# Attention with a mixture of experts: maxima moved ahead of queries and keys, scatters redistributed, slot tables of eight

### What does this kernel compute?

```python
xn = layernorm(x)
q, k, v = split_heads(xn @ w_qkv.T + b_qkv)              # 16 heads of 16
attn = softmax(q @ k.T / sqrt(16)) @ v @ w_o.T + b_o
topk_w, topk_ids = top_k(softmax(xn @ gate_w.T), 6)      # 64 experts
topk_w = topk_w / sum(topk_w)
routed = sum over the 6 experts e of topk_w[e] * ((silu(g_e) * u_e) @ w_down[e].T)
shared = (silu(sg) * su) @ ws_down.T
out = x + attn + routed + shared
```

### What does the change do?

The maximum of an odd half-batch, until now issued between the moves of queries and those of keys, is issued ahead of both. GpSimd issues 18 scatters instead of 8 ahead of the query split of batch 3, and 9 instead of 8 ahead of that of batches 4 to 7, so that 22 instead of 36 follow the last split. `ids` and `wcol` become rings of eight, and VectorE's wait for a free slot goes four experts further back. The bias matmul of the values gets 128 contraction rows instead of 33, the added ones zero, with a memset of `bv2` on GpSimd for which ScalarE waits once.

```diff
-    bv2 = sb("bv2", [33, D], f32r)
-    pick = sb("pick", [33, P], f32r)
+    bv2 = sb("bv2", [P, D], f32r)
+    pick = sb("pick", [P, P], f32r)
-    wcol = sb("wcol", [P, 4, 2], f32)
+    wcol = sb("wcol", [P, BODY, 2], f32)
-    ids = sb("ids", [P, 4, 2], i32)
+    ids = sb("ids", [P, BODY, 2], i32)
@@ SyncE, qk_move
                 sp.wait_ge(ready, b + 1)
-                if landed is k_in[s] and b >= 2:
-                    maxima_move(sp, 2 * b - 3)
@@ SyncE, attention
         maxima_move(sp, 0)
-        qk_move(2)
         for b in range(B + 1):
+            if 2 * b + 1 < 2 * B:
+                maxima_move(sp, 2 * b + 1)
+            if b + 2 < B:
+                qk_move(b + 2)
             if 2 * b + 2 < 2 * B:
                 maxima_move(sp, 2 * b + 2)
...
                 sp.dma_start(out_v[:, 2 * b - 2:2 * b, :], base[:, 2 * b - 2:2 * b, :]).then_inc(out_w, 16)
-            if b + 3 < B:
-                qk_move(b + 3)
-            elif 2 * b + 3 < 2 * B:
-                maxima_move(sp, 2 * b + 3)
@@ GpSimd
+        link(pool.memset(raw32(bv2[:, :]), 0.0))
+        pool.sem_inc(bv_set, 1)
...
-        BEFORE_Q, BEFORE_K = 8, 4
+        BEFORE_Q, BEFORE_K = 9, 4
+        first = 0
         for b in range(3, B):
-            first = (BEFORE_Q + BEFORE_K) * (b - 3)
-            scatter(first, BEFORE_Q)
+            before_q = 2 * BEFORE_Q if b == 3 else BEFORE_Q
+            scatter(first, before_q)
             stage_low("q", b)
-            scatter(first + BEFORE_Q, BEFORE_K)
+            scatter(first + before_q, BEFORE_K)
             stage_low("k", b)
-        first = (BEFORE_Q + BEFORE_K) * (B - 3)
+            first += before_q + BEFORE_K
         scatter(first, TILES * K - first)
@@ ScalarE
-        nc.scalar.activation(bv2[:, :], bv[:, :], ACT.Copy).then_inc(bv_hi, 1)
+        sc.wait_ge(bv_set, 1)
+        nc.scalar.activation(bv2[0:33, :], bv[:, :], ACT.Copy).then_inc(bv_hi, 1)
@@ VectorE, weights_of(i, c)
-            wait(y_free, BODY * i + c - 2)
+            wait(y_free, BODY * i + c + 2 - BODY)
```

More of the change, by code:

```diff
@@ L210, in block_kernel @@
     wq_in, w_in0, wo_in, b_in = sem("wqkv_in"), sem("weights_in"), sem("wo_in"), sem("bias_in")
+    bv_set = sem("bias_rows_zeroed")
     wo_hi, wo_lo, top_ok, v_set = sem("wo_high"), sem("wo_low"), sem("largest_ok"), sem("values_padded")
@@ L621, in add @@
             for j in range(2):
-                pool.indirect_dma_start(sums[n], bass.IndirectOffsetOnAxis(ap=ids[:, c % 4, j:j + 1], axis=0),
+                pool.indirect_dma_start(sums[n], bass.IndirectOffsetOnAxis(ap=ids[:, c % BODY, j:j + 1], axis=0),
                                         y[:, c % 4, j, :], None, compute_op=ALU.add).then_inc(added[n], 16)
@@ L1248, in weighted @@
                 nc.scalar.activation(y[:, c % 4, j, :], PB[OT_B[c % 2]][:, j * D:(j + 1) * D],
-                                     ACT.Copy, scale=wcol[:, c % 4, j:j + 1]).then_inc(y_ok, 1)
+                                     ACT.Copy, scale=wcol[:, c % BODY, j:j + 1]).then_inc(y_ok, 1)
         def step(i, c, first=False, last=False, tail=False):
@@ L1648, in weights_of @@
             wait(r_in[s], 16 * (BODY // 4 * i + c // 4) + 16)
-            wait(y_free, BODY * i + c - 2)
-            nc.vector.tensor_copy(ids[:, s, :], xin[:, s, :, C_TOK].bitcast(i32))
+            wait(y_free, BODY * i + c + 2 - BODY)
+            nc.vector.tensor_copy(ids[:, c % BODY, :], xin[:, s, :, C_TOK].bitcast(i32))
             nc.vector.tensor_scalar_add(ecur[:, s:s + 1], ecur[:, s:s + 1], 4.0).then_inc(w_step, 1)
@@ L1656, in weights_of @@
             wait(w_step, 2 * BODY * i + 2 * c + 2)
-            nc.vector.tensor_reduce(wcol[:, s, :], wtmp[:, :, :], AX.X, ALU.add).then_inc(wcol_ok, 1)
+            nc.vector.tensor_reduce(wcol[:, c % BODY, :], wtmp[:, :, :], AX.X, ALU.add).then_inc(wcol_ok, 1)
         def step(i, c, first=False, last=False, tail=False):
```

### Where does the old version spend its time?

The page is one execution under the profiler, slowest core; times in us unless marked ns, Lnnn a source line. Parts: engine busy times, 40 slices in busy tenths (PEclk is TensorE's granted clock), DMA queues, the critical chain, the costliest instruction groups (busy, mean ns, idle before and its releaser), DMA issues.

```text
span 607.0 us, 13334 instructions
## 1 busy us (share of the span) xinstructions
PE 521.5 (86%) x4058; PEld 453.7 (75%) x4058; DVE 446.7 (74%) x1087; ACT 382.7 (63%) x811; POOL 378.8 (62%) x314
## 2 busy tenths in 40 slices
PE   1786988779999999885789999999999999999930
PEld 1576877756666656552689999999999999999920
DVE  5877889756676766662379888888888888889720
ACT  2356222246666756474468888888888888888820
POOL 2268836343776657773047777777767677777760
PEclk9998999798999989897989999999999999999975
DMA  8999994055696677663079999999999999999857
GB/s 275 311 236 290 267 315 161 1 151 94 158 225 148 166 160 195 218 201 133 17 187 242 241 257 251 247 243 251 254 238 257 249 250 246 245 248 241 161 67 138
DMA packets 89758, 124.98 MB, mean 206 GB/s; under 512 B 9661, under 2 KB 65918, under 8 KB 89460
## 3 DMA queue, kind: packets, MB, share of 16 engines
q1 hardware_dynamic: 66404, 92.19, 53.9%
q0 software_dynamic: 23312, 32.26, 29.0%
HBM read 58.99 MB, written 54.79 MB: 187 GB/s over the span
## 4 chain that ended last, share of the span: by engine, by line
PE 32%; DMA 19%; issue 15%; POOL 13%; DVE 9%; ACT 5%; SPq 3%; POOLq 0%; DVEq 0%; ACTq 0%
PE bank L659 9%; DMA out<-y,ids 8%; PE bank L661 7%; PE bank L660 7%; POOL slot_rows L595 6%; DMA sums<-y,ids 5%; POOL out L622 3%; POOL sums L622 3%; SPq L430 3%; DMA QS<-mTs 2%; PE bank L746 1%; PE bank L921 1%; PE bank L762 1%; DMA base<-x 1%; ACT full L1130 1%
## 5 line engine op out<-in xcount | busy, mean ns | idle before, releaser
L622 POOL DMA_INDIRECT out<-y,ids x64 | 105.3, 1646 | 67.7 <-ACT y L1248 35.4
L622 POOL DMA_INDIRECT sums<-y,ids x64 | 101.3, 1582 | 33.7 <-issue 21.9
L595 POOL DMA_INDIRECT slot_rows<-XE,posi x96 | 93.3, 972 | 35.2 <-issue 35.2
L1564 DVE TENSOR_REDUCE mx<-bank 128x2 f32<-128x512 f32 x128 | 84.7, 689 | 36.2 <-PE bank L730 29.2
L1193 ACT ACTIVATE EX<-bank 128x512 f32<-128x512 f32 x128 | 72.1, 601 | 41.1 <-PE bank L746 40.5
L659 PE MATMUL bank<-GH,xTH 128*128 128x352 f32 x256 | 93.6, 366 | 0.8 <-DVE xTL L1341 0.8
L661 PE MATMUL bank<-GH,xTL 128*128 128x352 f32 x256 | 83.0, 324 | 0.0
L660 PE MATMUL bank<-GL,xTH 128*128 128x352 f32 x256 | 82.4, 322 | 0.0
L659 PE MATMUL bank<-DH,aTH 88*128 88x256 f32 x256 | 74.3, 290 | 6.8 <-DVE aTL L1341 6.3
L661 PE MATMUL bank<-DH,aTL 88*128 88x256 f32 x256 | 72.4, 283 | 0.0
L660 PE MATMUL bank<-DL,aTH 88*128 88x256 f32 x256 | 72.3, 283 | 0.0
(11 more groups left out here) (162 smaller groups left out, 1407.0 us busy)
## 6 DMA issues: line engine op xcount, KB each, us to landing
raw<-wgu SPq DMA_DIRECT2D x64, 352.0 KB
slot_rows<-fill SPq DMA_DIRECT2D x64, 272.0 KB, 6.8
xin<-slot_rows SPq DMA_DIRECT2D x64, 272.0 KB, 4.8
raw<-wd SPq DMA_DIRECT2D x64, 176.0 KB
QS<-qhi SPq DMA_DIRECT2D x32, 128.0 KB
KS<-khi SPq DMA_DIRECT2D x32, 128.0 KB
sums<-fill SPq DMA_DIRECT2D x9, 256.0 KB, 5.9
base<-x SPq DMA_DIRECT2D x4, 512.0 KB, 8.9
```

Of the source, the lines that this page charges most:

```text
L595: pool.indirect_dma_start(xs_d, bass.IndirectOffsetOnAxis(ap=posi[:, i:i + 1], axis=0), XE[:, i // K, :], None).then_inc(scat_in, 16)
L622: pool.indirect_dma_start(sums[n], bass.IndirectOffsetOnAxis(ap=ids[:, c % 4, j:j + 1], axis=0), y[:, c % 4, j, :], None, compute_op=ALU.a ...
L1564: nc.vector.tensor_reduce(mx[:, b % 2, :, h], s_bank(n)[:, :] .rearrange("p (j n) -> p j n", j=2), AX.X, ALU.max, negate=True)\
```

### What were the times without the change?

| | |
|---|---|
| time, median of 3 runs | 610.53 us (605.67 to 614.12) |
| profiled execution | 608.62 us, span 607.0 us |
| busy: PE, DVE, ACT, POOL | 521.5, 446.7, 382.7, 378.8 us |

### What was predicted before the run?

TensorE was taken to set the pace in attention and the hand-over to the experts, except where it waits. Gains of 6.9 + 5 + 2 + 1.5 = 15.4 us from 610.5 us gave 595 us, between 588 and 604 us.

### Did it help?

The kernel now needs 1.2% more time.

The kernel became slower: 615.21 us (median of 20 executions, 608.67 to 620.14) against 608.73 us (20 executions, 600.6 to 614.5); the ratio is 1.0125, with a 95% interval of 1.0088 to 1.0163, a loss of 1.25% that is clear of the noise. Ratios are formed from the faster executions of each kernel, so that they can differ from the quotient of two medians. The profiled execution took 616.83 us, its span is 615.2 us, against 607.0 us before.

The account below looks back on a forecast made before the run.

Parts of the forecast that it names:

- 6.9 us for the scatters: TensorE's wait at the transposes of the first expert's rows: gone, as GpSimd's last scatter ends 18 us earlier; 6.9 us gained.
- 5 us for the maxima: Second scores in attention: odd maxima leave before six moves of queries, saving 5 of 6.1 us in four TensorE waits.
- 2 us for the clock: TensorE in attention: granted clock at 0.8 to 0.9 after waits; fewer waits return some 2 us, an estimate.
- 1.5 us for the tables: Experts: rings of eight remove VectorE's 12.0 us and perhaps 1.5 of TensorE's 4.8 us of waits.
- the way to a loss: Attention: moves of queries stand behind a late maximum, staging and splits slip, five batches lose 3 us each; 612 us.

### Why was the prediction wrong?

The forecast of 595 us added up 6.9 us for the scatters, 5 us for the maxima, 2 us for the clock and 1.5 us for the tables. The main cause of the loss is the order in which SyncE's queue was filled: put in front of the moves of queries and keys, the maximum of an odd half-batch made the queue stand until TensorE and VectorE had produced it. With that order put back and the rest of the change kept, the kernel took 601.3 us (ratio to before 0.988); with the whole change 615.2 us (1.0125); with the order alone in the old kernel 622.9 us (1.028). The order costs some 14 us (615.2 against 601.3 us) and turns a gain into a loss.

The step that failed was to book 5 of the 6.1 us that TensorE waited for maxima in flight as a gain, as if leaving earlier in the queue cost nothing behind it. The waits for maxima did go. But the forecast had not looked when a maximum is ready. In the code the moves of queries can start as soon as the last scores of a batch are issued; before the change they went out 0.5 us after the store that precedes them, and the maximum was made while the six of them were issued, in the batch shown from 167.8 to 172.3 us, VectorE's copy of it ending at 172.0 us. The maximum is transposed only behind the first two heads of the next batch. With the maximum in front, the moves therefore went out 7.4 us after that store. TensorE then waited 11.5 us before the first scores, which read the late keys (none before), and ScalarE 10.4 us for the buffer of late queries, by which TensorE's wait for ScalarE's staging rose from 1.0 to 4.1 us. From the first second scores to the first expert's rows, attention took 165.8 us; with only the order put back it took 150.6 us. The Trainium skill, in "DMA: Bandwidth & Descriptors", section "Anatomy of one DMA — SWDGE (gpsimd) path", says of the DMA engines, in a section on DMAs that GpSimd issues, that they do not wait on semaphores, and that such a wait happens on the issuing sequencer before dispatch. The trace agrees for SyncE: its sequencer issued nothing from 174.7 to 180.5 us, though the low half of the queries behind it was done at 172.1 us and the last scores of the batch before at 173.2 us.

When the odd maxima were transposed two heads earlier and the new order was kept, the waits of 11.5 and 10.4 us fell to 2.9 and 1.7 us, and the kernel took 600.5 us (ratio to before 0.993, 0.986 to 0.9999). What the earlier transposes give by themselves is not measured well: in the old order the kernel took 597.7 us with them and 601.3 us without, but the first figure rests on 4 scattered executions. Those 3.6 us are far from the 14.7 us that the same edit gave in the new order. That shows the readiness of the maximum, and not its place alone, as the cause.

The forecast had named the way to a loss, late moves of queries that delay ScalarE's staging and GpSimd's splits at 3 us in each of five batches, and priced it at 612 us. In kind that is what happened: ScalarE waited 10.4 us for the moves, and the last split came 12.9 us late. But nothing of it was set against the 5 us in the sum, and it had no chance of its own: 612 us lies inside "within 2%", which had 0.32, as the measured time does, and "slower" had 0.04. No row of SyncE's queue stood behind that. It left out the half that weighs at least as much, TensorE's wait of 11.5 us before the first scores. That 612 us lies near 615.2 us is in part luck: 4.4 us of the 8.2 us by which the profiled execution grew were lost ahead of attention, of which the forecast had nothing. With only the tables and the bias matmul changed 3.4 us were lost there too in the profiled execution, though that kernel was no slower as a whole; why stays open.

The step on the scatters, 6.9 us gained because the last one ends 18 us earlier, was right in its mechanism. With their new distribution alone the last one started 22.3 us earlier than before, TensorE's wait of 6.9 us for the first expert's rows went, and the kernel took 599.98 us, with a ratio to before of 0.994 (0.988 to 0.999). With the whole change the last scatter started only 5.4 us earlier, since the last split had moved back by 12.9 us; TensorE was then so late itself that it did not wait.

The 1.5 us from the tables of eight slots did not come: VectorE's wait of 12.0 us for free slots went, but with tables and bias matmul alone the ratio was 0.999 (0.994 to 1.004), and from the first add of the experts to the merge it took 281.8 us against 282.0. VectorE's wait was not on the path there. The 2 us for a higher granted clock can't be seen by themselves: over the profiled execution the mean was 0.953 before and 0.945 after.

### What carries over to other kernels?

Before a transfer is moved forward in a queue that issues in order, look up when its data is ready, and not only how long its reader waits: everything behind it inherits that wait (here 5.7 us in a batch). Where a small transfer must overtake large ones, produce it earlier first. And a loss that a forecast can name should be priced from the rows of the queue concerned, and stand in the sum, before the gain on the same waits is booked.

### What did the runs show that was not expected?

The delay of a few us in the issue of moves was not regained by the DMA engines. In the batch shown, twelve moves of 128 KB and the scatters beside them shared the engines: from 176 to 200 us the transfers of SyncE's queue took 35.2% of the engines' time and the scatters 34.4%. With the new order the moves of low halves of keys took a median of 6.4 us from issue to landing, in the old order with only the tables and the bias matmul changed 4.6 us: moves that were issued later also landed more slowly, for a reason that no run shows. Before the change the issue of the last move of keys in such a batch ended at 177.7 us, so by these figures it landed at about 182 to 184 us (an estimate), 2 to 4 us ahead of the pair of scores at 185.9 us that needs it. That was all the slack there was, less than the 5.7 us that the queue now stands still.
